# Sorted edge rows kept on chip and scattered right-aligned by rank, with twelve early edges in three pieces instead of eight in two

### What does this kernel compute?

```python
h = relu(layernorm(x))                       # layer 0
h_neigh = segment_sum(h[src], dst) / max(deg, 1)
x = x + relu(h @ W_self + h_neigh @ W_neigh + b)

h = relu(layernorm(x))                       # layer 1
xs = h[src]
e = sigmoid(relu(concat(xs, h[dst]) @ We1 + be1) @ We2 + be2)
m = e * xs
node = concat(segment_max(m, dst), segment_sum(m, dst), h)
x = x + (h + relu(node @ Wn1 + bn1) @ Wn2 + bn2)
```

### What does the change do?

A node's early edges become up to 12, in three pieces of four, whose sources must lie in the first 16, 48 and 80 tiles. A gather group holds six pieces (24 gathers), and the groups begin beside pair 8 instead of 10; 41 of the 49 groups stand beside pairs and eight behind the last pair. The sorted rows stay in SBUF (`rows_sb`) and are also scattered, one node a row, into `ranked_rows` (zeroed first), shifted so that the late edges of every node begin at column 12. The late edges and the early pieces are then read by plain loads, where 98 gathers by offset and a record with the early ids did it. The number of early edges is worked out once for all tiles instead of in every sorted half. Three words of each node and its rank travel with its own row and are loaded at the end of layer 0.

```diff
-EARLY = 8
-READY = (20, 52)
-PIECE = EARLY // 2
-GROUP_PIECES = 5
+EARLY = 12
+READY = (16, 48, 80)
+EPIECES = len(READY)
+PIECE = EARLY // EPIECES
+GROUP_PIECES = 6
...
-    GROUPS_E = -(-2 * T // GROUP_PIECES)
+    GROUPS_E = -(-EPIECES * T // GROUP_PIECES)
     GROUPS_L0 = TPAIRS - FIRST_E
...
@@ GpSimd
-            def record_scatter(lo, hi):
+            def row_scatter(lo, hi):
                 for t in range(lo, hi):
                     pool.indirect_dma_start(
-                        records[:, :], bass.IndirectOffsetOnAxis(ap=rec[:, t, META:META + 1], axis=0),
-                        rec[:, t, 0:META], None).then_inc(s_recw, 16)
+                        ranked_rows[:, :], bass.IndirectOffsetOnAxis(ap=row_at[:, t, :], axis=1),
+                        rows_sb[:, t, :], None).then_inc(s_recw, 16)
...
-            def late_edges(it):
-                for h in range(2):
...
-                        gather(runs[:, h, k, :], sorted_rows[:, :], tstage[:, h, k, 0:1], axis=1
-                               ).then_inc(s_late[h], 16)
...
             early_gather(TPAIRS // 2, 0, READY[-1])
-            early_rest(GROUPS_L0)
+            for g in range(GROUPS_L0, GROUPS_E):
+                early_rest(g)
...
@@ SyncE
+            def load_late(it, h):
+                sp.dma_start(runs[:, h, :, :], ranked_by_tile[:, bass.ds(it * (2 * THALF) + h * THALF, THALF), EARLY:RROW]
+                             ).then_inc(s_late[h], 16)
...
             sp.wait_ge(s_recw, 16 * T)
-            sp.dma_start(ranked[:, :, :], records.rearrange("(p t) w -> p t w", p=P)).then_inc(s_rank, 16)
+            for h in range(2):
+                load_late(0, h)
+            for s in range(EPIECES):
+                sp.dma_start(pieces_of[:, s * T:(s + 1) * T, :], ranked_by_tile[:, :, s * PIECE:(s + 1) * PIECE]
+                             ).then_inc(s_rank, 16)
...
+            sp.dma_start(ranked_f[:, :, :], own_rows.rearrange("(p t) w -> p t w", p=P)[:, :, 0:WORDS]
+                         ).then_inc(s_words, 16)
...
@@ VectorE
-                st.done(v.tensor_scalar(first_4[:, :, :], skey[:, :, 0:PIECE], ready_key[:, 0:1], None, ALU.is_gt))
-                st.link(v.tensor_scalar(ready[:, :, :], skey[:, :, 0:EARLY], ready_key[:, 1:2], None, ALU.is_gt))
...
+            for s in range(EPIECES):
+                st.link(v.tensor_scalar(near, rows_sb[:, :, 0:EARLY], ready_key[:, s:s + 1], None, ALU.is_lt))
+                st.link(v.tensor_reduce(counted[s][:, :], near, AX.X, ALU.add))
...
+            v.scalar_tensor_tensor(out=row_at[:, :, 0], in0=cols[:, :], scalar=float(RROW), in1=early_n[:, :],
+                                   op0=ALU.mult, op1=ALU.add).then_inc(s_rec, 1)
...
@@ ScalarE, ahead of layer 1
             for e in range(GROUP_PIECES):
-                act.wait_ge(s_ew[e], 16 * (GROUPS_E - (e >= LAST_E)))
+                act.wait_ge(s_ew[e], 16 * GROUPS_E)
```

More of the change, by code:

```diff
@@ L48 @@
 PCOLS = 2
-EARLY = 8
-READY = (20, 52)
-PIECE = EARLY // 2
-GROUP_PIECES = 5
+EARLY = 12
[3 more added lines that the diff above has]
+GROUP_PIECES = 6
 WINDOW = 32
-SROW = RUN + EARLY
+RROW = EARLY + RUN
 FAR_KEY = float(1 << 20)
-META = 4 + EARLY
+WORDS = 4
 PIECES = 3
@@ L118, in gnn_kernel @@
     FIRST_E = READY[0] // 2
-    GROUPS_E = -(-2 * T // GROUP_PIECES)
-    LAST_E = 2 * T - (GROUPS_E - 1) * GROUP_PIECES
+    GROUPS_E = -(-EPIECES * T // GROUP_PIECES)
     GROUPS_L0 = TPAIRS - FIRST_E
-    GROUPS_1 = T // GROUP_PIECES // 2 * 2
-    assert FULL == T - 1 and 0 < REST and GROUPS_L0 == GROUPS_E - 1
+    GROUPS_OF = [s * T // GROUP_PIECES // 2 * 2 for s in range(EPIECES)] + [GROUPS_L0 - 1]
+    assert FULL == T - 1 and 0 < REST and GROUPS_E * GROUP_PIECES == EPIECES * T and GROUPS_L0 < GROUPS_E
     assert FIRST_E % 2 == 0 and TPAIRS % 2 == 1
+    assert all(READY[s] <= 2 * (FIRST_E + GROUPS_OF[s]) for s in range(EPIECES))
     ROW = max(r for r in range(1, T * D // (PARTS * PCOLS) + 1) if E % r == 0)
@@ L154, in gnn_kernel @@
     extra_rows = dram("extra_rows", (NP, D), F32)
-    sorted_rows = dram("sorted_rows", (NP, SROW), I32)
-    records = dram("records", (NP, META), I32)
+    sorted_rows = dram("sorted_rows", (NP, RUN), I32)
+    ranked_rows = dram("ranked_rows", (NP, RROW), I32)
     stream = dram("stream", (P, STREAM), I32)
     WROW = D + H
-    OWN = H + 2 * D
+    OWN = WORDS + H + 2 * D
+    B_AT, X_AT, H_AT = WORDS, WORDS + H, WORDS + H + D
     own_rows = dram("own_rows", (NP, OWN), F32)
@@ L163, in gnn_kernel @@
     PROW = PIECE * WROW
-    early_rows = dram("early_rows", (P, 2 * T * PROW), F32)
+    early_rows = dram("early_rows", (P, EPIECES * T * PROW), F32)
     with ExitStack() as ctx:
@@ L196, in gnn_kernel @@
         zcols = sb("zcols", [P, RUN], I32)
-        rec = sb("rec", [P, T, META + 1], I32)
-        ranked = sb("ranked", [P, T, META], I32)
+        rec = sb("rec", [P, T, WORDS], I32)
+        row_at = sb("row_at", [P, T, 1], I32)
+        ranked_f = sb("ranked", [P, T, WORDS])
+        ranked = ranked_f[:, :, :].bitcast(I32)
         deg = sb("deg", [P, T])
@@ L227, in gnn_kernel @@
         ebuf = extra_f[:, 0:GROUP_PIECES * PROW].rearrange("p (e k w) -> p e k w", e=GROUP_PIECES, w=WROW)
-        onehot_flat = extra_f[:, 0:BINS * T]
+        rows_sb = extra_f[:, :].bitcast(I32).rearrange("p (t k) -> p t k", k=RUN)
+        near = counts_f[:, 0:T * EARLY].rearrange("p (t k) -> p t k", k=EARLY)
+        onehot_flat = counts_f[:, T * D:T * D + BINS * T]
         order_flat = counts_f[:, 0:BINS * T]
@@ L271, in gnn_kernel @@
         valid = sb("valid", [P, THALF, RUN])
[L272 to L275, removed]
         early_n = sb("early_n", [P, T])
         late_n = sb("late_n", [P, T])
-        ready_key = sb("ready_key", [P, 2])
+        ready_key = sb("ready_key", [P, EPIECES])
         thr = sb("thr", [1, 1])
-        pieces_of = sb("pieces_of", [P, 2 * T, PIECE], I32)
+        pieces_of = sb("pieces_of", [P, EPIECES * T, PIECE], I32)
         estage = sb("estage", [P, 2, GROUP_PIECES, PIECE], I32)
@@ L313, in gnn_kernel @@
         normed = sb("normed", [P, D])
-        node = sb("node", [P, 2, H + 2 * D + H])
-        node_id = sb("node_id", [P, 2, 1], I32)
+        node = sb("node", [P, 2, OWN + H])
         own = sb("own", [P, 4, OWN])
@@ L381, in gnn_kernel @@
         s_rfree = sem("s_rfree")
+        s_rzero = sem("s_rzero")
         s_rec = sem("s_rec")
         s_recw = sem("s_recw")
+        s_words = sem("s_words")
         s_rank = sem("s_rank")
@@ L652, in early_rest @@
             def early_rest(g):
-                for e in range(LAST_E):
+                for e in range(GROUP_PIECES):
                     pool.wait_ge(s_ew[e], 16 * g)
                     for k in range(PIECE):
-                        gather(ebuf[:, e, k, :], hA_table[0:(READY[1] + 1) * P, :],
+                        gather(ebuf[:, e, k, :], hA_table[0:(READY[-1] + 1) * P, :],
                                pieces_of[:, g * GROUP_PIECES + e, k:k + 1]).then_inc(s_eg[e], 16)
@@ L662, in _ @@
                     own_rows_of(j, c)
-                    record_scatter((4 + 2 * j + c) * REC_PART, min(T, (5 + 2 * j + c) * REC_PART))
+                    row_scatter((4 + 2 * j + c) * REC_PART, min(T, (5 + 2 * j + c) * REC_PART))
             own_scatter(2)
[L665 to L669, removed]
+            with in_one_block(pool, 3, FIRST_E) as j:
                 own_scatter(j)
             pool.wait_ge(s_row, 16)
[L672 to L676, removed]
-                for c in range(2):
[L678 to L684, removed]
-            early_rest(GROUPS_L0)
+            for h in range(2):
+                pool.wait_ge(s_srtw[h], 16 * TITER)
+            pool.wait_ge(s_recw, 16 * T)
+            for s in range(EPIECES):
+                for c in range(2):
+                    pool.wait_ge(s_hAw[c], 16 * (READY[s] // 2))
+                first = (FIRST_E + GROUPS_OF[s]) // 2
+                if s == 0:
+                    for c in range(2):
+                        early_gather(first, c, READY[0])
+                    first += 1
+                with in_one_block(pool, first, (FIRST_E + GROUPS_OF[s + 1]) // 2) as jj:
+                    for c in range(2):
+                        early_gather(jj, c, READY[s])
+            early_gather(TPAIRS // 2, 0, READY[-1])
+            for g in range(GROUPS_L0, GROUPS_E):
+                early_rest(g)
             with pool.If(highest_degree(pool) > RUN):
@@ L740, in _ @@
                          zeros[:, 0:D].unsqueeze(1).to_broadcast([P, T, D])).then_inc(s_xzero, 16)
+            sp.dma_start(ranked_rows.rearrange("(t p) w -> p t w", p=P),
+                         zeros[:, 0:RROW].bitcast(I32).unsqueeze(1).to_broadcast([P, T, RROW])).then_inc(s_rzero, 16)
             sorted_by_tile = sorted_rows.rearrange("(t p) w -> p t w", p=P)
@@ L745, in _ @@
                     wait_alone(sp, s_srt, 4 * it + 2 * h + 2)
```

(125 more changed lines are left out.)

25 lines of the change are left out of this document (7 added, 18 removed).

### Where does the old version spend its time?

The page is one execution under the profiler, slowest core; times in us unless marked ns, Lnnn a source line. Parts: engine busy times, 40 slices in busy tenths (PEclk is TensorE's granted clock), DMA queues, the critical chain, the costliest instruction groups (busy, mean ns, idle before and its releaser), DMA issues.

```text
span 8286.0 us, 109330 instructions
## 1 busy us (share of the span) xinstructions
PE 3932.0 (47%) x25175; PEld 3531.9 (43%) x25176; DVE 4262.7 (51%) x9019; ACT 1851.7 (22%) x3839; POOL 3687.5 (45%) x3884
## 2 busy tenths in 40 slices
PE   0006666666666666434434444444444444445442
PEld 0005665555555555433333333443334444444442
DVE  5765554444444444345545555555555555555552
ACT  4105454444444444300000000000000000000000
POOL 5232223333333333455555555555544555544445
PEclk9998887887877777655555555555555555555555
DMA  6100112222222222332222222222222222222221
GB/s 199 33 17 15 30 32 86 75 84 75 84 75 83 76 81 82 95 73 75 75 74 75 76 72 77 77 76 78 79 74 79 76 83 79 81 77 83 78 79 33
DMA packets 401432, 611.85 MB, mean 74 GB/s; under 512 B 191149, under 2 KB 274195, under 8 KB 401323
## 3 DMA queue, kind: packets, MB, share of 16 engines
q0 software_dynamic: 182688, 377.75, 17.0%
q1 hardware_dynamic: 149573, 130.11, 4.8%
q10 hardware_dynamic: 69094, 103.21, 4.1%
HBM read 470.99 MB, written 118.43 MB: 71 GB/s over the span
## 4 chain that ended last, share of the span: by engine, by line
issue 24%; PE 23%; another core or an unknown queue 18%; DVE 15%; DVEq 10%; ACT 5%; ACTq 3%; POOL 1%; SPq 0%; DMA 0%; POOLq 0%; PEld 0%
PE ps L1786 7%; PE ps_acc L1794 7%; DVE act_w L1424 4%; ACT counts_f L1583 3%; DVEq L1418 3%; DVE chunk_max L1440 3%; PE ps_acc L1862 2%; PE ps_acc L1764 2%; DVEq L1489 2%; DVEq L1435 2%; DVE pre L1418 1%; DVE msg L1435 1%; DVE z L1430 1%; ACTq L1649 1%
## 5 line engine op out<-in xcount | busy, mean ns | idle before, releaser
L573 POOL DMA_INDIRECT counts_f<-hA_table,stage x2496 | 2368.3, 949 | 2279.6 <-PEq L1916 976.0
L1764 PE MATMUL ps_acc<-msg,ident 128*128 128x64 f32 (+1 forms) x4974 | 1231.1, 427 | 2050.3 <-DVE msg L1435 1736.7
L1764 PEld LDWEIGHTS ps_acc<-msg,ident 128*128 128x128 f32 x4974 | 1116.2, 328 | 2156.8 <-DVE msg L1435 1813.6
L1583 ACT ACTIVATE counts_f<-ps 128x784 bf16<-128x784 f32 x1568 | 1262.9, 823 | 1794.8 <-remote 873.3
L1786 PE MATMUL ps<-hot 128*128 128x196 bf16 x6272 | 918.7, 275 | 1024.7 <-ACT counts_f L1583 648.2
L1794 PE MATMUL ps_acc<-pieces_f,counts_f 128*128 128x192 bf16 x9604 | 1172.5, 269 | 1.4 <-issue 1.0
L1786 PEld LDWEIGHTS ps<-hot 128*128 128x128 bf16 x6272 | 593.4, 106 | 1163.9 <-issue 1127.2
L1418 DVE TENSOR_TENSOR pre<-counts_f,ps 128x512 f32 (+1 forms) x854 | 585.5, 686 | 889.1 <-issue 827.9
L1435 DVE TENSOR_TENSOR msg<-counts_f,ps 128x256 f32<-128x256 f32 x854 | 356.7, 418 | 1288.5 <-remote 871.9
L1794 PEld LDWEIGHTS ps_acc<-pieces_f,counts_f 128*128 128x128 bf16 x9604 | 1015.1, 143 | 8.9 <-issue 1.7
L1672 ACT ACTIVATE ps<-z,be_col 128x4 f32<-128x4 f32 x854 | 228.1, 267 | 3287.9 <-DVE z L1430 1973.5
(11 more groups left out here) (243 smaller groups left out, 3248.2 us busy)
## 6 DMA issues: line engine op xcount, KB each, us to landing
early_rows<-extra_f SPq DMA_DIRECT2D x196, 384.0 KB
counts_f<-early_rows ACTq DMA_DIRECT2D x98, 768.0 KB
counts_f<-hA_table,stage POOLq DMA_INDIRECT x2496
counts_f<-counts_f SPq DMA_DIRECT2D x78, 288.0 KB
own<-own_rows ACTq DMA_DIRECT2D x98, 128.0 KB
extra_f<-hA_table,estage POOLq DMA_INDIRECT x780
hA_table<-node ACTq DMA_DIRECT2D x98, 96.0 KB
sorted_rows<-srt SPq DMA_DIRECT2D x14, 252.0 KB, 2.6
```

The source lines that it names most:

```text
L573: return pool.indirect_dma_start(to, None, table, bass.IndirectOffsetOnAxis(ap=idx, axis=axis))
L1583: act.activation(counts[:, c, nodes, :].rearrange("p (b h) t -> p b (h t)", h=2), ps_pairs[g & 1][:, :].rearrange("p (b w) -> p b w", b=BA ...
L1764: return pe.matmul(ps_sum[:, 0:D], ident[:, :], rows, start=False, stop=False, skip_group_check=True)
```

### How fast was the old version?

| what | value |
|---|---|
| time, median of 3 runs | 8285.53 us (8280.49 to 8291.38) |
| the profiled execution: its own time, and its span | 8287.66 us, 8286.0 us |
| busy share of the span: PE, PEld, DVE, ACT, POOL | 47%, 43%, 51%, 22%, 45% |
| first load of `early_rows` for layer 1 | 3483.9 us after the span's start |
| chunks of layer 1 (operations of L1418) | 854 |
| queue q1: packets, and their share of 16 engines' span | 149,573, 4.8% |
| VectorE, 290 to 700 us: the nine operations of L1043 to L1053, 14 of each, busy | 25.8 us |
| load of `ranked` from `records`, issue to landing | 3.9 us |

### Faster or slower?

The kernel now needs 6.7% more time.

The changed kernel takes 8838.33 us (8829.96 to 8841.38, median of 8), the kernel before beside it 8282.98 us (8279.19 to 8292.72): a ratio of 1.0667, 95% interval 1.0655 to 1.0679. The profiled execution spans 8834.1 us against 8286.0 us, 548 us more.

| stretch, by its end | before, us | after, us | difference |
|---|---|---|---|
| head, to the first new node values (L1281, now L1291) | 679.0 | 657.1 | -21.9 |
| pairs to the ninth (no early gathers yet) | 425.8 | 336.1 | -89.7 |
| the 40 pairs behind it | 2338.2 | 2585.9 | +247.7 |
| to GpSimd's last own rows | 30.0 | 35.2 | +5.2 |
| to the first load of `early_rows` | 10.9 | 251.0 | +240.1 |

A forecast was written before the change was run, and what follows sets the result against it. The start of layer 1 was taken to count most, with gathers not setting layer 1's pace. 8,286 + 235 - 60 - 28 + 50 + 25 = 8,508 us; predicted 8,490 us, as layer 1 may give back more, range 8,340 to 8,580.

The forecast's parts named there:

- The gathers behind the last pair: Start of layer 1: 192 early gathers remain behind the last pair, ScalarE waits for them, 188 x 1.25 = 235 us added.
- The gathers beside the pairs: Layer 0's pairs: the prediction's sum has no term for more early gathers issued there.
- The late gathers removed from the pairs: Four late gathers a tile fewer, some 380 of 2,496; the sum has no term for a gain in layer 0's pairs.
- Layer 1: VectorE's waits at L1435 and L1418: few short tiles lose the stop where the inner loop turns back; 60 us back.
- Two steps of the argument: Layer 1: chunks stay near 854; gathers run ahead and don't set the pace, as GpSimd waits 1,381 us in 4,000.
- short tiles lose the stop where the inner loop turns back: Layer 1: the few short tiles with one turn or none lose VectorE's once-a-tile stop; estimated 60 us back.
- The head: Head: nine small operations per sorted half go, compares of about 10 us come back; 28 us gained.
- The small loads: Pieces' 37,632 packets in the queue of layer 0's tiles, 50 us lost; words' 12,544 packets ahead of layer 1, 25 us.
- The strongest way to the other side: Layer 1: VectorE waits for landing gathers; 380 fewer give back 475 us, about 8,060 us; faster by over 0.2%: 0.14.

### Why was the prediction wrong in size, though right in sign?

The forecast was 8,490 us, 8,340 to 8,580; the kernel took 8,838 us, 1.0667 times the 8,283 us of before. The main cause is the third early piece: with two pieces again and all else of the change kept, the kernel took 7,991 us, on other chips, where the changed one took 8,696 us and the one before 8,124 to 8,126 us. The piece costs 705 us: some 273 us in layer 0's pairs, 239 us behind the last pair and 194 us in layer 1. The rest of the change gains 135 us.

- **The gathers behind the last pair, forecast at +235 us: right.** From GpSimd's last own rows to layer 1's first load of early rows it went from 10.9 to 251.0 us, +240 us. 192 gathers stand there in order, and ScalarE waits for all. With half of them, in a run on the other chips, it was 135.5 us.
- **The gathers beside the pairs, not in the sum at all: the step that failed first.** The prediction has no term for 24 gathers a pair instead of 20, and for groups two pairs sooner, and gives no reason for leaving them out; its sum goes as if they cost layer 0 nothing. They cost 248 us over the last 40 pairs. On the other chips a pair took 36.3 us without gathers and 47.5, 58.2 and 63.8 us with 12, 20 and 24: 0.9 us for each of the first twelve and about 1.35 us for each one more, above the 1.25 us that GpSimd needs to issue one. With the gathers' bytes cut to a third or their rows to a half, the pair stayed at 63.6 and 63.7 us. In the timeline TensorE, VectorE and ScalarE stand 6 to 9 us while a burst of twelve gathers runs: VectorE and ScalarE wait for work that TensorE has done already (13.3 us lie between the end of its transposes of source ids and VectorE's operation that reads them, 0.3 to 0.7 us without gathers), and TensorE then waits for ScalarE.
- **The late gathers removed from the pairs, not in the sum: a gain.** The 14 late gathers a pair that plain loads replaced gave pairs 4 to 8 back 18 us each, 54 to 36 us, or 1.3 us a gather, though some small VectorE work went with them; to the ninth pair 90 us. The forecast saw neither side of this, and so the gain hides part of what it missed.
- **Layer 1, forecast at -60 us: the sign was wrong, +167 us, the second step that failed.** Two steps of the argument hold. Chunks went from 854 to 862, and gathers don't set the pace there: with 352 fewer, GpSimd waited longer for ring places. What was missed is an order in the program. ScalarE copies the output of the tile before between the third and the fourth gate (the weights of a chunk's edges, which it computes); TensorE computes that output behind the last early chunk, and with a third chunk that comes later. VectorE then waits 5.8 us a tile for the fourth gate, where it waited 2.1 us. Computing the output one chunk sooner took 253 us off the whole kernel. With that, layer 1 was 62 us shorter than with two pieces (4,621.9 against 4,684.1 us). That this is near the 60 us of the forecast doesn't show its reason, that short tiles lose the stop where the inner loop turns back; no run tested it.
- **The head, forecast at -28 us: -22 us.**
- **The small loads, forecast at +50 and +25 us: not seen.** The 37,632 packets of 16 bytes went from 800 to 822 us at 12 ns each, where the forecast charged the profile's mean of 43 ns, and the two pairs that they fell into took 34 and 36 us. The first load of early rows and the first VectorE operation behind it lie 11 us apart, 7 us before; by that the load of the words cost some 4 us there at most. A queue's mean packet was the wrong price for its smallest ones, and a transfer's engine time isn't a delay where the path has slack.
- **The strongest way to the other side, layer 1 waiting for landing gathers and 475 us back: it isn't so.** 352 fewer gave back some 60 us at most. The time given for that way, 8,060 us, doesn't follow from its terms either: with 475 us for the 60 the sum is 8,093 us.

The pair's missing cost could be seen in the trace of before: the third pair, without gathers, took 34 us, those with 14 took 54 us and those with 20 took 59 us. Their work on VectorE differs a little, so that wasn't proof, but the forecast didn't lay the length of a pair beside the number of gathers in it.

Why TensorE's signals come late in a burst stays open. The Trainium skill (Runtime: NRT & Kernel Launch, Instruction fetch mechanics) says that a taken branch to a page that isn't loaded makes the engine wait for a load of its program. The loops of layer 0 turn back in pairs with and without gathers, and the pairs without stay at 36 us, so by that rule alone the stops would not come with the gathers; whether such loads are slowed by a burst no run here shows. A stop of TensorE's own program alone doesn't explain it: in the timeline TensorE began later matmuls at 2622.2 us, while VectorE's operation that reads its result of 2615.5 us began only at 2628.7 us.

### What carries over to other kernels?

An engine's idle time doesn't make its work free: before work is moved beside a loop, compare the length of the loop's passes that have that work with those that have none. When an unrolled stretch grows by a step, look at what every engine has placed "after the last step" and "after step two", since places that met at two steps part at three. A stage that waits for all of a prefetch pays for whatever of it is issued behind the stage ahead.

### What did the runs show of the hardware that was not expected?

- A gather issued by GpSimd beside other work cost that work up to 1.35 us (36.3 us a pair without, 47.5 us with 12, 63.8 us with 24), whether it brought 768 or 256 bytes a row, and for 128 rows or 64.
- During such bursts finished work of TensorE reached VectorE late: 13.3 us from the end of a matmul to the operation that waits for it with 24 gathers a pair, 10.4 us with 20, 4.9 us with 12, and 0.3 to 0.7 us without. Why isn't shown.
- The clock granted to TensorE was lower the more gathers, and so stops, a pair had: 0.98 in the pairs without gathers, 0.86 with 12 and 0.77 with 24 a pair. Its share in the pair's length wasn't separated. Behind a stop four matmuls of L1791 took 0.81 us, ahead of it 0.52 us.
